# Score banks as a ring of five, an exponential per bank, one bank of attention sums, and all attention steps in pairs

### What does this kernel compute?

```python
# x: (16, 2048, 1024); 16 heads of 64; all weights 1024 x 1024
def attn(x):
    keys    = x @ triu(Wk).T
    queries = x @ tril(Wq).T
    values  = x @ Wv.T                      # each reshaped to (b, t, 16, 64)
    dot = einsum('bqhs,bkhs->bhqk', queries, keys) / sqrt(64)
    att = softmax(dot, axis=-1)
    return einsum('bhqk,bkhs->bqhs', att, values).reshape(b, t, e) @ Wu.T + bu

def ffn(x):
    pooled = x.reshape(*x.shape[:-1], 1024 // 64, 64).sum(axis=-2)
    return einsum('bsd,od->bso', x, weight) + pooled @ disha

x = x + layernorm(attn(layernorm(x)))
x = x + layernorm(ffn(layernorm(x)))
```

### What does the change do?

The two double score banks become one ring of five single banks: head h of step s goes to bank (2s+h) mod 5. ScalarE makes one exponential of 128x512 per head and signals each; TensorE waits for the one that frees the bank it needs. The sums have one bank, so the first sums of a set wait for `norm` of the set before. Every step is taken in a pair. The early transposes, which used both banks of sums, use that one and the ring's last; the last two row blocks use the ring's first four.

```diff
@@ -25,6 +25,7 @@
 NIT = NB * NTC
 QR = 10
 TB = 9
+NRB = 5
 PACE0, PACE1, PACE2 = 25, 34, 22
 EPS = 1e-5
 SCALE = 0.125
@@ -434,8 +435,8 @@
 
     fam1, famy, famx, famf = fam("fa", 4), fam("fy"), fam("fx"), fam("ff")
 
-    psS = [pst("psS0", 1024), pst("psS1", 1024)]
-    psO = [pst("psO0", 512), pst("psO1", 512)]
+    psS = pst("psS", NRB * 512)
+    psO = pst("psO", 512)
     psF = [pst("psF0", 512), pst("psF1", 512)]
 
     lnp = [lnb[0], lnb[1], lnb[2], lnx2]
@@ -467,6 +468,15 @@
     dve_own, pool_own = sem("dve_own"), sem("pool_own")
     v_rdy, r_rdy = sem("v_rdy"), sem("r_rdy")
 
+    def rbank(s, h):
+        return (2 * s + h) % NRB * 512
+
+    def turn_bank(h):
+        return psO[:, :] if h == 0 else psS[:, (NRB - 1) * 512:NRB * 512]
+
+    def tail_f(k):
+        return psS[:, (1 - k) * 1024:(2 - k) * 1024]
+
     a_order = [g[1] for g in tt.order if g[0] == "A"]
     last = [lnx2, lnb[0]]
@@ -554,20 +564,20 @@
 
             u, sub, j = tt.step(s)
             b, w, fc = tt.units[u]
-            ps = psS[s % 2]
+            ra, rb = rbank(s, 0), rbank(s, 1)
             if u == 0 and sub == 0:
                 e.wait_ge(f_ev, max(tt.at[("Q", 0, 0, 0)], tt.at[("K", 0, 0, (2 * j + 1) // 4)]) + 1)
             elif sub == 0 and j == 0:
                 e.wait_ge(f_ev, max(tt.at[("Q", b, w, fc)], tt.at[("K", b, fc, 3)]) + 1)
-            if s >= 2:
-                e.wait_ge(p_exp, s - 1)
+            if 2 * s + 1 >= NRB:
+                e.wait_ge(p_exp, 2 * s + 2 - NRB)
             q0 = (u % QR) * 512 + sub * 256
             for i in range(2):
                 k0 = fc * T + (2 * j + i) * 128
-                e.matmul(ps[:, i * 256:(i + 1) * 256], kfm[0:64, k0:k0 + 128],
+                e.matmul(psS[:, ra + i * 256:ra + (i + 1) * 256], kfm[0:64, k0:k0 + 128],
                          qf[0:64, q0:q0 + 256], start=(i == 0), stop=True,
                          tile_position=(0, 0), skip_group_check=True)
-                m = e.matmul(ps[:, 512 + i * 256:512 + (i + 1) * 256], kfm[64:128, k0:k0 + 128],
+                m = e.matmul(psS[:, rb + i * 256:rb + (i + 1) * 256], kfm[64:128, k0:k0 + 128],
                              qf[64:128, q0:q0 + 256], start=(i == 0), stop=True,
                              tile_position=(64, 0), skip_group_check=True)
             m.then_inc(s_mm, 1)
@@ -577,16 +587,16 @@
             u, sub, j = tt.step(s)
             b, w, fc = tt.units[u]
             n = s // 8
-            ps, p = psO[n % 2], pt[s % 4]
+            ps, p = psO, pt[s % 4]
             if s == 0:
                 e.wait_ge(ones_v, 1)
-            if j == 0 and n >= 2:
-                e.wait_ge(nrm, n - 1)
+            if j == 0 and n >= 1:
+                e.wait_ge(nrm, n)
             if u == 0 and sub == 0:
                 e.wait_ge(f_ev, tt.at[("V", 0, 0, j)] + 1)
             elif sub == 0 and j == 0 and w == 0 and fc % 2 == 0:
                 e.wait_ge(f_ev, tt.at[("V", b, fc // 2, 7)] + 1)
-            e.wait_ge(p_exp, s + 1)
+            e.wait_ge(p_exp, 2 * s + 2)
             for i in range(2):
                 kc = 2 * j + i
                 for h in range(2):
@@ -703,7 +713,7 @@
                     e.wait_ge(tr_ev, 2 * tc + h - 1)
                 for i in range(4):
                     dc = 4 * h + i
-                    m = e.matmul(psO[h][:, i * 128:(i + 1) * 128],
+                    m = e.matmul(turn_bank(h)[:, i * 128:(i + 1) * 128],
                                  lnp[tc % 4][:, dc * 128:(dc + 1) * 128], idn[:],
                                  start=(i == 0), stop=True, skip_group_check=True)
                 m.then_inc(tr_mm, 1)
@@ -715,13 +725,15 @@
             group(g, 0, tt.parts(g))
             if i < NTC - 6:
                 turn(6 + i)
-            if i in (4, 8):
+            if i in (4, 9):
+                if i == 9:
+                    e.wait_ge(tr_ev, 2 * NTC)
                 s_step(i // 2 - 2)
                 s_step(i // 2 - 1)
         e.wait_ge(tr_ev, 2 * NTC)
         def paired(s):
             s -= s % 2
-            return s < 8 or sum((hi - lo) * tt.cost(g) for k in (s, s + 1) for g, lo, hi in tt.fill[k]) > 1.1
+            return True
 
         for s in range(NG):
             if paired(s):
@@ -747,13 +759,13 @@
             if k:
                 e.wait_ge(t_xe, 1)
             for dc in range(NDC):
-                m = e.matmul(psS[0][:, dc * 128:(dc + 1) * 128], lnb[2][:, dc * 128:(dc + 1) * 128],
+                m = e.matmul(psS[:, dc * 128:(dc + 1) * 128], lnb[2][:, dc * 128:(dc + 1) * 128],
                              idn[:], start=(dc % 4 == 0), stop=True, skip_group_check=True)
             m.then_inc(t_x, 1)
             e.wait_ge(t_xe, k + 1)
             for i in range(NDC):
                 for half in range(2):
-                    m = e.matmul(psS[1 - k][:, half * 512:(half + 1) * 512],
+                    m = e.matmul(tail_f(k)[:, half * 512:(half + 1) * 512],
                                  last[k][:, i * 128:(i + 1) * 128],
                                  wft[:, i * D + half * 512:i * D + (half + 1) * 512],
                                  start=(i == 0), stop=(i == NDC - 1))
@@ -776,7 +788,7 @@
                 e.wait_ge(tr_mm, 2 * tc + h + 1)
                 dst = lnxt[:].rearrange("p (dc t) -> p dc t", dc=NDC)
                 e.activation(dst[:, 4 * h:4 * h + 4, tc * 128:(tc + 1) * 128],
-                             psO[h][:, :].rearrange("p (dc t) -> p dc t", dc=4), AF.Copy
+                             turn_bank(h).rearrange("p (dc t) -> p dc t", dc=4), AF.Copy
                              ).then_inc(tr_ev, 1)
 
         def exp(s):
@@ -784,8 +796,10 @@
             e.wait_ge(s_mm, s + 1)
             if s >= 4:
                 e.wait_ge(av_mm, s - 3)
-            e.activation(pt[s % 4][:, :], psS[s % 2][:, :], AF.Exp, scale=SCALE
-                         ).then_inc(p_exp, 1)
+            for h in range(2):
+                r = rbank(s, h)
+                e.activation(pt[s % 4][:, h * 512:(h + 1) * 512], psS[:, r:r + 512], AF.Exp,
+                             scale=SCALE).then_inc(p_exp, 1)
 
         normalise(0)
         for tc in range(NTC):
@@ -793,15 +807,12 @@
                 normalise(tc + 1)
             if tc in (11, 12):
                 exp(tc - 11)
-            if tc == 15:
-                exp(2)
             turned(tc)
-        exp(3)
-        for s in range(4, NG):
+        for s in range(2, NG):
             exp(s)
         for k in range(2):
             e.wait_ge(t_x, k + 1)
-            e.activation(last[k][:], psS[0][:, :], AF.Copy).then_inc(t_xe, 1)
+            e.activation(last[k][:], psS[:, 0:1024], AF.Copy).then_inc(t_xe, 1)
 
 
     def dve_program(e):
@@ -886,7 +897,7 @@
         def norm(n):
 
             u, sub, _ = tt.step(8 * n)
-            ps, j = psO[n % 2], n % 2
+            ps, j = psO, n % 2
             o4 = ps[:, 0:264].rearrange("p (h qb c) -> p h qb c", h=2, qb=2)
             e.wait_ge(av_mm, (n + 1) * 8)
             own.tick(e.reciprocal(rct[j][:].rearrange("p (h qb) -> p h qb", h=2),
@@ -1028,7 +1039,7 @@
                     n = it[1]
                     k = n - (NIT - 2)
                     e.wait_ge(t_f, k + 1)
-                    stats(famf[n % 2], psS[1 - k])
+                    stats(famf[n % 2], tail_f(k))
                     moments(famf[n % 2])
                 elif it[0] == "Tb":
                     n = it[1]
@@ -1039,7 +1050,7 @@
                     own.wait()
                     own.tick(e.tensor_scalar(x[:], x[:], f["nb"], None, ALU.subtract))
                     own.wait()
-                    e.scalar_tensor_tensor(x[:], psS[1 - (n - (NIT - 2))][:, :], f["rstd"], x[:],
+                    e.scalar_tensor_tensor(x[:], tail_f(n - (NIT - 2)), f["rstd"], x[:],
                                            ALU.mult, ALU.add).then_inc(o_rdy, 1)
                 elif it[0] == "Fa":
                     n = it[1]
@@ -1121,7 +1132,7 @@
                     load_wv(it[1], it[2])
                 elif it[0] in ("wu", "wf"):
                     k, i = it
-                    e.wait_ge(p_exp, s)
+                    e.wait_ge(p_exp, 2 * s)
                     e.dma_start((wut if k == "wu" else wft)[:, i * D:(i + 1) * D],
                                 w_d[k][i * 128:(i + 1) * 128, :]
                                 ).then_inc(ld_wu if k == "wu" else ld_wf, 16)
```

### Where does the old version spend its time?

One profiled execution on the slowest core, in us unless ns is written; L12 is line 12 of the kernel. 1 busy time (PEld: TensorE's weight loads), 2 busy tenths in 40 slices (PEclk: granted clock), 3 DMA queues, 4 the chain that ended last, 5 costly groups with the idle time before them and its releaser, 6 DMA issues.

```text
span 1340.5 us, 42417 instructions; the slowest of 8 cores (1334.4 to 1340.5 us)
## 1 busy us (share of the span) xinstructions
PE 1221.3 (91%) x15680; PEld 660.0 (49%) x15680; DVE 762.2 (57%) x1547; ACT 1043.5 (78%) x1075; POOL 122.7 (9%) x237
## 2 busy tenths in 40 slices
PE   4899999999999999989999999998999999889984
PEld 2665554644444444554555556444444444445441
DVE  5544446465467676533546464566677665457755
ACT  6677888889987788878877777776898888968750
POOL 3211000011000100000000000010001000000000
PEclk9999999999999999999999999998999999989987
DMA  9556423145223313522021121023213311212110
GB/s 266 106 88 118 98 70 74 57 94 111 65 54 65 89 64 90 124 72 39 14 65 34 42 57 47 19 51 77 78 38 89 90 39 54 64 47 56 64 64 32
DMA packets 86643, 96.11 MB, mean 72 GB/s; under 512 B 53424, under 2 KB 67760, under 8 KB 86448
## 3 DMA queue, kind: packets, MB, share of 16 engines
q1 hardware_dynamic: 73776, 75.58, 18.6%
q0 software_dynamic: 12672, 17.83, 9.8%
HBM read 82.38 MB, written 28.84 MB: 83 GB/s over the span
## 4 chain that ended last, share of the span: by engine, by line
PE 72%; ACT 12%; issue 6%; DVE 6%; DMA 2%; POOL 1%; ACTq 0%; DVEq 0%; POOLq 0%; SPq 0%
PE psO L596 19%; PE psS L567 18%; ACT pt L787 12%; PE psF L680 8%; PE psF L689 7%; PE psF L648 7%; PE psF L636 4%; PE psF L625 4%; DMA wqb<-wq 1%; PE psF L667 1%; PE psF L657 1%; PE psS L570 1%; DVE yt L877 0%; PE psO L706 0%; DMA lnxt<-ln_b 0%
## 5 line engine op out<-in xcount | busy, mean ns | idle before, releaser
L787 ACT ACTIVATE pt<-psS 128x1024 bf16<-128x1024 f32 x1024 | 1005.7, 1028 | 237.8 <-PE psS L570 209.9
L567 PE MATMUL psS<-qf,kfm 64*128 64x256 bf16 x2048 | 382.9, 274 | 47.2 <-ACT pt L787 45.2
L596 PE MATMUL psO<-vp,pt 128*128 128x65 bf16 x8192 | 408.4, 195 | 0.7 <-ACT pt L787 0.7
L596 PEld LDWEIGHTS psO<-vp,pt 128*128 128x128 bf16 x8192 | 303.1, 98 | 184.3 <-issue 184.3
L570 PE MATMUL psS<-qf,kfm 64*128 64x256 bf16 x2048 | 385.7, 275 | 0.0
L567 PEld LDWEIGHTS psS<-qf,kfm 64*128 64x128 bf16 x2048 | 123.0, 94 | 303.3 <-issue 284.8
L648 PE MATMUL psF<-wvb,lnxt 128*128 128x256 bf16 x1024 | 140.2, 276 | 5.8 <-DMA lnxt<-ln_b 2.7
L689 PE MATMUL psF<-wft,lnx 128*128 128x512 bf16 x480 | 130.6, 382 | 0.4 <-issue 0.2
L680 PE MATMUL psF<-wut,aot 128*128 128x512 bf16 x480 | 128.8, 381 | 1.7 <-DVE yt L877 1.5
L570 PEld LDWEIGHTS psS<-qf,kfm 64*128 64x128 bf16 x2048 | 118.9, 94 | 0.0
L648 PEld LDWEIGHTS psF<-wvb,lnxt 128*128 128x128 bf16 x1024 | 91.3, 99 | 18.5 <-issue 7.5
(11 more groups left out here) (91 smaller groups left out, 878.1 us busy)
## 6 DMA issues: line engine op xcount, KB each, us to landing
xt<-x SPq DMA_DIRECT2D x54, 512.0 KB, 3.9
out<-xt SPq DMA_DIRECT2D x32, 512.0 KB, 2.8
aot<-o_b SPq DMA_DIRECT2D x30, 256.0 KB, 3.2
o_b<-obt SPq DMA_DIRECT2D x56, 128.0 KB, 1.8
wvb<-wv POOLq DMA_DIRECT2D x8, 512.0 KB, 5.8
ln_b<-lnt SPq DMA_DIRECT2D x16, 256.0 KB, 2.5
lnxt<-ln_b SPq DMA_DIRECT2D x16, 256.0 KB, 4.9
wut<-x SPq DMA_DIRECT2D x4, 512.0 KB, 12.1
```

The source lines that it names most:

```text
L567: e.matmul(ps[:, i * 256:(i + 1) * 256], kfm[0:64, k0:k0 + 128], qf[0:64, q0:q0 + 256], start=(i == 0), stop=True, tile_position=(0, 0), s ...
L596: m = e.matmul(ps[:, c0:c0 + 65], p[:, h * 512 + i * 256 + qb * 128: h * 512 + i * 256 + (qb + 1) * 128], vp[:, v0:v0 + 65], start=(kc == ...
L787: e.activation(pt[s % 4][:, :], psS[s % 2][:, :], AF.Exp, scale=SCALE).then_inc(p_exp, 1)
```

### How fast was the old version?

| | |
|---|---|
| median of 3 runs | 1341.87 us (1338.95 to 1342.02) |
| span of the profiled execution, slowest core (core 7) | 1340.5 us |
| spans of the eight cores | 1334.4 to 1340.5 us, granted clock 0.981 to 0.988 |
| TensorE busy (matmul; weight load) | 1221.3 us, 91%; 660.0 us, 49% |
| ScalarE busy | 1043.5 us, 78% |
| VectorE busy | 762.2 us, 57% |
| GpSimd busy | 122.7 us, 9% |
| chain that ended last | PE 72%, ACT 12%, issue 6%, DVE 6%, DMA 2% |
| TensorE waiting at the scores for the exponential | 45.2 us in 151 waits, the longest 0.6 us |
| weight loads of the sums (L596), idle before | 184.3 us, all "issue", 0.21 us at each turn from scores to sums |
| one reciprocal (L892), one product (L902), the longest VectorE operations | 177 ns, 425 ns, 1.28 us |

### Did it help?

The kernel now needs 3.1% more time.

The changed kernel takes 1383.5 us against 1341.9: ratio 1.0309, 95% interval 1.0293 to 1.0324. It is 42 us slower, where 39 us faster was forecast.

The account below looks back on a forecast made before the run. The prediction took most attention steps to be bound by TensorE's own order of work. From 1341.9 us, -60 + 8 + 15 + 2 gave about 1307 us, and 4 us back gave 1303 us, range 1275 to 1333.

Parts of the forecast that it names:

- all steps in pairs: Attention steps: pairing saves 0.11 us on each of 550 single steps where TensorE is the bound, 60 us.
- an exponential per bank: ScalarE's exponentials in halves: 0.04 us more on some 200 steps bound by ScalarE, 8 us lost.
- one bank of sums: Every eighth step's sums wait for reciprocal and product, usually covered: 0.12 us for each of 128, 15 us lost.
- fifth score bank: Attention steps that waited: overlap gained there gives perhaps 4 us back.
- the beginning: Start of the kernel: loses about 2 us.
- My own way to the other side: Single bank: VectorE's 1.28 us operations leave TensorE waiting 0.6 us at 128 turns, 77 us, about 1365 us; slower 0.11.

### Why was the prediction wrong?

The main cause is the single bank of attention sums. With pairs and half exponentials in place, taking away the second bank cost 90 us (ratio to the kernel before 1.0617 against 0.9950); put alone into the kernel before it cost 103 us. In the changed kernel TensorE stands idle 110 us ahead of its sums (the matmuls of exponentials times values), 0.7 us in the kernel before. The whole, in one order in which the parts can be put in (in another they come out differently: halves alone cost 15 us, the single bank alone 103):

| part | forecast | measured |
|---|---|---|
| all steps in pairs | -60 us | -32 us |
| an exponential per bank | +8 us | +26 us |
| one bank of sums | +15 us | +90 us |
| fifth score bank | -4 us | -41 us |
| the beginning | +2 us | in the row above |
| sum | -39 us | +42 us |

The measured rows are rounded. The beginning went as forecast: in the traces the first sums start at 64.3 us with the change, on average over the cores, at 62.2 us in the kernel before and at 62.3 us with four score banks.

**The single bank, +15 us forecast, +90 measured: the step that failed.** I took 0.12 us for each of 128 turns from one set of sums to the next, since filler and scores usually cover reciprocal and product (177 and 425 ns). I had looked at the length of the two operations and not at when VectorE comes to them. It works in order, and layer-norm operations and evictions of 0.7 to 1.3 us stand ahead: the reciprocal started 1.34 us after the last sums on average. 73 of 127 turns waited over 0.3 us, 108 us together, 1.5 us each. The trace of the kernel before already held the answer: its reciprocals started 0.79 us after the last sums on average, its bank was free 1.54 us after them, and the next sums began after 1.08 us, in the other bank. One such turn (start, length; L596 sums, L892 reciprocal, L902 product):

```profile
508.64 0.42 PE L596 MATMUL psO<-vp,pt 128*128 128x65 bf16 x8
...
510.47 0.68 PE L596 MATMUL psO<-vp,pt 128*128 128x65 bf16 x16
511.11 0.81 DVE L1025 TENSOR_SCALAR lnb<-xt,fx 128x1024 bf16<-128x1024 f32 x1 [0.87 <-POOL fx L1132]
511.84 0.17 DVE L892 RECIPROCAL rct<-psO 128x4 f32<-128x4 f32 x1
512.12 0.42 DVE L902 TENSOR_TENSOR ob<-psO,rct 128x256 bf16<-128x256 f32 x1
```

The last sums of the set end at 509.06, the next set's begin at 510.47, and the bank is free at 512.54, behind layer-norm operations and VectorE's wait of 0.87 us for GpSimd. Summed over the 90 turns where the next sums came before the bank was free, that was 80 us of overlap that a single bank must turn into waiting. Pairing alone already lengthened the delay of the reciprocal from 0.79 to 1.26 us on average, and nearly as much overlap was left, 79 us at 70 turns. My own way to the other side, 0.6 us a turn and 1365 us, was the right mechanism with too small a number, and I gave it one chance in ten. When, on the changed kernel, the timetable gave VectorE no layer-norm work in the last two steps of each set, about half of that work went from ahead of the reciprocals, and 38 us came back.

**The clock, left out.** In the changed kernel about half of the waits of 1.6 us or more at the sums were followed by a stretch at a granted clock of 0.50. The cores spend 72 us of the attention part so, 12 us before. With four score banks, going from two banks of sums to one made TensorE's same 15,688 matmuls take 20.4 us more busy time; the rest of that step is 63 us of idle time. With the second bank of sums kept, paired steps and half exponentials left the clock at 0.985 to 0.992.

**Pairs, -60 us forecast.** The saving at the turns was right: weight loads of the sums stood still 108.6 us instead of 184.3 in the kernel with pairs alone. What I missed is where the steps land. By the steps of the traces (an estimate) a pair costs TensorE 1.15 us plus its filler, but ScalarE needs 1.84 us for its exponentials, so with under 0.7 us of filler the pair runs at ScalarE's pace; single steps reached that pace only under about 0.24 us of filler each. Steps at that pace, whose exponential starts less than 1 us after the one before, rose from 399 to 610, and I had left out only 180. TensorE's waits for ScalarE rose from 45.2 to 71.7 us. The 75.7 us of stops less these 26.5 would still leave 49 us where 32 were measured, so some 17 us of the loss stay unplaced. The Trainium skill, page TensorEngine Tiling (Array Packing), Key Properties, says that a change of tiling mode drains TensorE; by that rule the trace agrees, with 0.21 us of stopped weight loads at each turn from the 64-row scores to the 128-row sums.

**Halves (two exponentials of 512 columns for one of 1,024), +8 us forecast.** The price of one step was nearly right: 0.955 us against 0.904 at the fastest, 0.051 us where I had 0.04. The number of steps was wrong. I charged it to 200 steps bound by ScalarE, but the kernel before has 399 at that pace, and pairs alone 610. All 610 would make 31 us; 26 us was measured. Without the pairs the halves cost 15 us (11 to 20), where 399 steps would make 20. So most such steps pay, and the count is not settled to better than that. The Trainium skill, page Perfetto Trace Analysis, Optimizing Scalar/DVE Operations, gives about 51 ns of access overhead for each ScalarE operation on PSUM; the measured 51 ns for one more operation a step agrees.

**The fifth bank, about -4 us forecast.** I treated it as a remainder. With it the scores of a step can start once the first half of the exponentials of two steps before is done, instead of both. Beside a single bank of sums it gave 41 us, with TensorE's waits at the scores falling from 81.1 to 34.4 us and those at the sums rising from 84.4 to 109.9. In the traces its idle time fell by 20 us and its busy time, for the same matmuls, by 18; why the busy time fell is not shown. What it would give beside two banks of sums can't be had in eight banks with two for filler, and was not tried.

The change spends eight banks otherwise, one from the sums for one to the scores: -41 us against +90. The same pairing with whole exponentials and the old banks took 1310.4 us.

### What carries over to other kernels?

Before a double buffer is given up, read from the trace when its bank is really free, through the queue of the engine that frees it, and when the next user starts; the overlaps, summed, are the least it costs. They were 80 us in the kernel before, where one bank alone then cost 103, and 72 us with pairs and halves in place, where it cost 90: the sum leaves out the 0.25 us from the product's end to the next sums, and the lower clock. The lengths of the freeing operations say little: together they were 0.6 us, and the delay ahead of them 2 us at the turns that waited. A saving on the busiest engine counts only down to the pace of the next one, so price each step as the larger of the two, and expect that engine's per-instruction overheads to matter on more steps afterwards.

### What did the runs show of the hardware?

- A wait of 1.62 us of an otherwise busy TensorE, 0.4 us of idle time shortly before it, was followed by a granted clock of 0.50: nine 256-column matmuls took 2.11 us, where seven took 0.93 us at full clock a little later. Such stretches come to 72 us per core.
- Splitting an exponential of 1,024 columns out of PSUM into two of 512 cost 0.051 us of ScalarE's pace, while the durations in the rows (1,028 ns against twice 621 ns) would suggest 0.21 us: they overlap.
- A wait for several things can be put down to the wrong one: 44.4 us ahead of the sums stood under the exponential, although the product ended 0.25 to 0.42 us before those sums and the exponentials that they needed had been done for at least 1.2 us, in all 32 cases.
